# Relu attention with paired logits, narrow context and GpSimd normalising, and two head groups side by side

## The chip, the cores and the metric

The kernel runs on one core of one Trainium2 chip. The metric is the device time of one execution, in microseconds. Before the change it took 1068.56 us, the median of three runs (1066.96 to 1070.91). The engines have their names in the profile: PE is TensorE (matmuls; PEld is its weight load), DVE is VectorE, ACT is ScalarE, POOL is GpSimd, SP is SyncE.

## The reference, cut to what matters

A layer on 128 sequences of 128 tokens with a width of 64, in three steps, each added to the stream `h`. The first builds a graph over equal tokens and averages embeddings by it. The second, which most of the change touches, is causal attention without softmax:

```
xn = layernorm(h)
q, k, v = xn @ Wq.T, xn @ Wk.T, xn @ Wv.T
logits = einsum('bld,bmd->blm', q, k);  logits[m > l] = 0
attn = relu(logits) / max(l, 1)
h = h + (attn @ v) @ Wo.T
```

The third is attention with 4 heads of width 16 and 4 experts each, with softmax over 128 tokens (which needs the maximum of each row), a gate, a feed-forward and two more layer norms:

```
sx = layernorm(h) @ hl_w + hl_b;  q (4 experts), k, v = sx @ wq, wk, wv
att = softmax(4 * q @ k.T + causal);  out = gate-weighted sum over experts of att @ v
h = h + ffn(out + residual)
```

All arithmetic is f32, except matmuls that find the row maxima, which are bf16.

## The kernel before, in words

There are three blocks of code one after the other, with a barrier between them: `token_graph` (up to about 150 us), `relu_attention` (150 to 252 us) and `head_attention` with the feed-forward (to the end). Each engine has its own program in a block, and semaphores order them. `H_all` holds the whole stream with the tokens in the partitions. The batches go in groups of four (GB = 4), 32 groups.

In the relu attention `rounds_out` writes the order out by hand: a round handles a pair of groups (u = 0 and 1) at each of its stages, and a stage with a larger lateness works on an older pair. There are 16 pairs. Of each group:

- VectorE normalises it: `norm` calls `LayerNorm.apply` (line 481), four tensor_scalar of 128x64 (line 485). It may run two groups ahead of the turns (`xn` has two buffers).
- TensorE turns it (line 591), two transposes in which two batches lie side by side, so that rows 0 to 63 hold the features of one batch and rows 64 to 127 those of the other. It projects (lines 597, 600) with the product of query and key weights and that of value and output weights, each laid out twice on the diagonal.
- ScalarE copies the turned input (`turned`, line 565), the queries (`queries`, line 572) and the values (`values`, line 579) out of PSUM. Line 572 writes the two batches of a pair into a block diagonal tile `ubd`, whose rest is zero (a GpSimd memset, line 519).
- TensorE forms the logits (line 607): one matmul on all 128 rows gives two batches of 128 columns each, 256 columns, thanks to the zeros. Group u uses bank 4+u.
- VectorE applies relu and the causal mask (`attend`, line 532), 128x512 at once.
- TensorE multiplies by the values (`context`, line 615): for each batch 128 columns, of which 64 are its own and 64 the other batch's.
- VectorE scales by 1/max(l,1) and adds to the stream (`store`, line 541), four operations of 128x64. A round later it takes the statistics of the next layer norm (line 493).

TensorE's order in a round is logits, turn, project, context, where the logits, the turns and the projections belong to three successive pairs.

In the head attention every group needs, before its scores, a turn, keys, values and queries in two halves (lines 971 to 996), and ScalarE empties each of these from PSUM (lines 894, 898, 906). Steady groups do it two groups ahead, between the scores of others. The first two groups are done before the loop, one after the other:

```
turn(0, 0); keys(0, 0); values(0, 0)
wait k 1; query(0, 0, 0); wait q 1; query(0, 0, 1); wait q 2
turn(1, 1); wait v 1; keys(1, 1); values(1, 1)
wait k 2; query(1, 1, 0); wait q 3; query(1, 1, 1)
```

All of it goes through banks 0 and 1 (values through 2 and 3), so that each step waits until ScalarE has emptied the one before. Then come the row maxima of group 0 (lines 1010, 1011, reduced by VectorE at line 774), which go by DMA into the queries (line 688), and the loop over groups (`periods`).

## Time and profile before

| | us |
|---|---|
| median of three runs | 1068.56 |
| profiled execution, own time | 1067.72 |
| span of its trace | 1065.8 |
| PE busy | 980.7 (92%) |
| PEld busy | 641.9 (60%) |
| DVE busy | 840.3 (79%) |
| ACT busy | 519.9 (49%) |
| POOL busy | 261.0 (24%) |

The mean granted TensorE clock is 0.931 of full speed (2.4 GHz); by stretches it is either 1.00 or 0.50 (1.2 GHz). Engines overlap, so the shares do not add up; a stage is limited by the engine that never waits in it. The share of an engine over the whole span says little about a stage. The ends of matmuls in the records are modelled, so the spacing of their starts tells more than their length. An f32 matmul stands in the records as two (x16 for eight matmuls).

### The profile page before, as it was taken

To read this page: it belongs to the slowest core of one execution; us is meant where nothing else is said; L and a number is where in the kernel's file an instruction comes from. 1 tells how busy PE (TensorE), PEld (TensorE's weight loads), DVE (VectorE), ACT (ScalarE), POOL (GpSimd) and SP (SyncE) were. 2 spreads that over 40 slices of the span, in tenths; PEclk is the share of its full clock that TensorE was granted. 3 is DMA by queue.
4 is the path that set the end of the run, shared out by engine and by line. 5 is a ranking of instruction groups with operands and counts; after the bars stand their busy time and mean duration, and the time that the engine had idled before them with its cause. 6 is when DMAs were issued, how large, how long until landed. Compare 5 with 4: busy or idle time off the path is not lost.

```text
span 1065.8 us, 25338 instructions
## 1 busy us (share of the span) xinstructions
PE 980.7 (92%) x8958; PEld 641.9 (60%) x8958; DVE 840.3 (79%) x2654; ACT 519.9 (49%) x946; POOL 261.0 (24%) x340
## 2 busy tenths in 40 slices
PE   4898979995799999999999999999999999968885
PEld 4898869994355555555555555555555555425554
DVE  3899989996377888888888888888888887736875
ACT  0111134452255655655665555565555656536663
POOL 0121210002004223322422332232232233242443
PEclk9956669996599999999999999999999999979998
DMA  3333300000000000000000000000000000000112
GB/s 105 111 97 102 106 4 2 1 2 10 11 19 17 14 14 22 13 14 22 14 13 14 22 14 13 23 13 13 16 20 13 14 22 14 3 1 21 40 49 52
DMA packets 52583, 29.02 MB, mean 27 GB/s; under 512 B 41682, under 2 KB 44130, under 8 KB 52466
## 3 DMA queue, kind: packets, MB, share of 16 engines
q1 hardware_dynamic: 39922, 20.76, 7.8%
q10 hardware_dynamic: 12544, 6.71, 2.3%
q8 instruction: 73, 1.20, 0.5%
q14 instruction: 44, 0.36, 0.1%
HBM read 13.80 MB, written 4.19 MB: 17 GB/s over the span
## 4 chain that ended last, share of the span: by engine, by line
PE 67%; DVE 3%; issue 2%; POOL 2%; ACT 1%; SPq 0%; DMA 0%; POOLq 0%; ACTq 0%
PE bank L1022 13%; PE bank L1034 12%; PE bank L1041 10%; PE bank L1010 9%; PE bank L996 7%; PE bank L1026 3%; PE bank L1011 3%; PE bank L978 2%; POOL c_qk L1206 2%; PE bank L986 2%; PE bank L1340 2%; PE bank L1354 1%; PE bank L1333 1%; DVE c_qk L1226 1%; PE bank L971 1%
## 5 line engine op out<-in xcount | busy, mean ns | idle before, releaser
L920 ACT ACTIVATE c_p<-bank 128x1024 f32<-128x1024 f32 x256 | 248.2, 1021 | 251.8 <-PE bank L1026 251.8
L774 DVE TENSOR_REDUCE c_nmax<-bank 128x4 f32<-128x512 f32 (+3 forms) x512 | 226.5, 485 | 61.5 <-PE bank L1011 59.5
L714 POOL TENSOR_TENSOR c_oz<-c_oz,c_gs 128x256 f32<-128x256 f32 x128 | 78.2, 642 | 496.7 <-DVE c_gs L816 496.7
L1022 PE MATMUL bank<-c_qk 32*128 32x512 f32 x1024 | 146.9, 643 | 0.4 <-DMA c_qk<-c_nmax_t 0.4
L1010 PE MATMUL bank<-c_kbd,c_qk 128*128 128x512 bf16 (+3 forms) x512 | 140.5, 315 | 1.2 <-DVE c_nmax L774 0.6
L1034 PE MATMUL bank<-c_p,c_v 128*32 128x512 f32 x1024 | 136.4, 604 | 4.0 <-ACT c_p L920 3.9
L1041 PE MATMUL bank<-w_sel,c_om 128*128 128x84 f32 x1024 | 137.4, 277 | 0.8 <-DVE c_om L783 0.8
L1041 PEld LDWEIGHTS bank<-w_sel,c_om 128*128 128x128 f32 x1024 | 124.1, 191 | 18.1 <-DVE c_om L783 1.7
L1022 PEld LDWEIGHTS bank<-c_qk 32*128 32x128 f32 x1024 | 40.2, 183 | 107.2 <-ACT c_qk L906 50.3
L783 DVE TENSOR_TENSOR c_om<-bank,c_live 128x512 f32<-128x512 f32 x128 | 88.2, 689 | 18.5 <-PE bank L1034 12.1
L906 ACT ACTIVATE c_qk<-bank,w_b_q 128x512 f32<-128x512 f32 x128 | 80.9, 683 | 36.2 <-PE bank L996 36.2
L1011 PE MATMUL bank<-w_tri,w_onehot 128*128 128x128 bf16 x512 | 96.3, 220 | 0.0
L1010 PEld LDWEIGHTS bank<-c_kbd,c_qk 128*128 128x128 bf16 x512 | 50.1, 98 | 60.2 <-issue 31.9
L1026 PEld LDWEIGHTS bank<-w_onehot,w_low 32*128 32x128 bf16 x2048 | 43.4, 93 | 69.8 <-issue 69.8
L303 ACT ACTIVATE a_xt<-bank,a_inv 128x128 f32<-128x128 f32 x64 | 18.4, 367 | 125.1 <-POOL a_inv L202 50.9
L996 PE MATMUL bank<-c_xt,w_q 64*128 64x256 f32 x512 | 76.5, 419 | 2.8 <-ACT c_qk L906 2.7
L795 DVE TENSOR_TENSOR c_oz<-bank,c_rs 128x320 f32<-128x320 f32 x128 | 62.9, 491 | 4.4
L337 PE MATMUL bank<-a_pe_rows,a_rel 128*128 128x65 f32 x256 | 54.2, 382 | 2.4 <-DVE a_rel L246 2.4
L996 PEld LDWEIGHTS bank<-c_xt,w_q 64*128 64x128 f32 x512 | 46.4, 194 | 12.6 <-ACT c_qk L906 4.2
L337 PEld LDWEIGHTS bank<-a_pe_rows,a_rel 128*128 128x128 f32 x256 | 52.4, 302 | 2.4 <-issue 2.4
L792 DVE RECIPROCAL c_rs<-bank 128x16 f32<-128x16 f32 x128 | 33.0, 257 | 25.2 <-PE bank L1041 24.3
L1026 PE MATMUL bank<-w_onehot,w_low 32*128 32x128 bf16 x2048 | 51.7, 215 | 0.0
(176 smaller groups left out, 1574.2 us busy)
## 6 DMA issues: line engine op xcount, KB each, us to landing
c_kbd<-c_qk SPq DMA_DIRECT2D x128, 64.0 KB, 2.0
a_id_rows<-in_x SPq DMA_DIRECT2D x16, 256.0 KB, 3.3
a_id_rows<-in_x ACTq DMA_DIRECT2D x16, 256.0 KB, 3.4
c_qk<-c_nmax_t SPq DMA_DIRECT2D x256, 4.0 KB
out_h<-c_qk SPq DMA_DIRECT2D x16, 256.0 KB, 2.6
a_pe_rows<-in_table SPq DMA_DIRECT2D x64, 32.0 KB, 2.4
a_pe_rows<-in_table ACTq DMA_DIRECT2D x64, 32.0 KB, 2.2
cst<-in_consts SPq DMA_DIRECT2D x1, 642.0 KB, 4.3
```

The source lines that it names most:

```text
L337: m = pe.matmul(ps[u][:, q * 66:q * 66 + H + 1], rel[:, s, q, :], pe_rows[:, s, q, :], start=True, stop=True)
L774: i = dve.tensor_reduce(nmax[:, u, b // 2, :, b % 2, a], MB[(3 * b + j) % 2][:, at:at + NH * w] .rearrange("p (n w) -> p n w", n=NH), X, A ...
L783: dve.tensor_tensor(om[:, b % 2].rearrange("p e (a s) -> p a e s", a=NBLK), OB.rearrange("p (a e s) -> p a e s", a=NBLK, e=NE), live[:, q ...
L906: i = act.activation(Q[:, q].rearrange("p b (a e s) -> p e b a s", a=NBLK, e=NE)[:, e].rearrange("p (k r) a s -> p k r a s", r=2), pair(0, ...
L920: act.activation(P[:, b % 2, 2 * h:2 * h + 2, :].rearrange("p n c -> p (n c)"), banks[:, 2 * h * 512:(2 * h + 2) * 512], ACT.Exp).then_inc ...
L996: m = pe.matmul(ps[r][:, k * 2 * T:(k + 1) * 2 * T], w_q[rows, 2 * half + k, :], xt[rows, q % 2, :], start=True, stop=True)
L1010: pe.matmul(o, x[:, 1::2], k[:, :, 1::2], start=(at == 0), stop=False, skip_group_check=True)
L1011: m = pe.matmul(o[:, :, a * BLK:w], onehot[:], tri[:], start=False, stop=True, skip_group_check=True)
L1022: pe.matmul(ps[n], K[r, q, b, :], Q[r, q, b, :], start=True, stop=False, skip_group_check=True)
L1026: m = pe.matmul(ps[n][:, a * T:(a + 1) * T], low[r, a, :], onehot[r, :], start=False, stop=True, skip_group_check=True)
L1034: m = pe.matmul(OB[32 * n:32 * n + 32, :], V[:, q, b, n, :], P[:, b % 2, n, :], start=True, stop=True)
L1041: m = pe.matmul(ZB[:, e * Z_COLS:(e + 1) * Z_COLS], om[:, b % 2, e, :], sel[:, e, :], start=True, stop=True)
```

## The change

In the relu attention:

- GpSimd normalises. The new `apply_by_groups` does a group with two tensor_tensor of 128x256, subtract and multiply, with mean and reciprocal deviation broadcast, and a wait on its own semaphore between them. The memset of `ubd` goes.
- The queries are copied by one activation of 128x256 into a plain tile `qt`. The logits are matmuls of 64 rows and 128 columns: for each pair of batches one on rows 0 to 63 into bank 4 and one on rows 64 to 127 into bank 5. Both groups of a round share the two banks: each has half the columns of both. So the first mask waits for the logits of both groups, and the logits of the next round for both masks.
- The mask reads two banks at once and takes the triangle from a tile `keep`, in which it stands twice.
- The context takes only the batch's own 64 columns of the values, and a group's four results lie together, so that one operation of 128x256 stores them.

In the head attention the first two groups are interleaved, the second on banks 6 and 7 (values as before), on TensorE and on ScalarE.

```diff
+    def apply_by_groups(self, pool, out, x, g, steps):
+        c = slice(g * GB, (g + 1) * GB)
+        pool.wait_ge(self.S["rstd"], g * GB // self.CHUNK + 1)
+
+        def each(t):
+            return t[:, c].rearrange("p (b o) -> p b o", o=1).to_broadcast([T, GB, H])
+        pool.tensor_tensor(out, x[:, c, :], each(self.mean), ALU.subtract).then_inc(steps, 1)
+        pool.wait_ge(steps, g + 1)
+        return pool.tensor_tensor(out, out, each(self.rstd), ALU.mult)
...
             @block.gpsimd
             def _(pool):
-                pool.memset(ubd[:], 0.0).then_inc(S["zeroed"], 1)
                 ffn_weights.zeros(pool)
+                def norm(it, g, u, s):
+                    at_least(pool, S["ps_xt"], g - 1)
+                    ln.apply_by_groups(pool, xn[:, u], H_all, g, S["apart"]).then_inc(S["xn"], 1)
+
+                rounds_out(NG // 2, [(0, norm)])
...
                 def attend(it, g, u, s):
-                    dve.wait_ge(S["ps_l"], g + 1)
+                    dve.wait_ge(S["ps_l"], g - u + 2)
                     at_least(dve, S["ps_c"], g - 1)
...
-                    for q in range(GB):
-                        o = (q % 2) * H
-                        i = dve.scalar_tensor_tensor(H_all[:, bass.ds(g * GB + q, 1), :], c[:, q:q + 1, o:o + H],
-                                                     cst[:, C_RC:C_RC + 1], H_all[:, bass.ds(g * GB + q, 1), :],
-                                                     ALU.mult, ALU.add)
-                    i.then_inc(S["h"], 1)
+                    h = H_all[:, g * GB:(g + 1) * GB, :].rearrange("p b c -> p (b c)")
+                    dve.scalar_tensor_tensor(h, ps[6 + u][:, 0:GB * H], cst[:, C_RC:C_RC + 1], h, ALU.mult, ALU.add).then_inc(S["h"], 1)
...
-                rounds_out(NG // 2, [(3, attend), (0, norm), (4, statistics), (3, store)])
+                rounds_out(NG // 2, [(3, attend), (4, statistics), (3, store)])
...
-                    for k in range(2):
-                        r = slice(k * H, (k + 1) * H)
-                        i = act.activation(ubd[r, s, :, k * T:(k + 1) * T],
-                                           ps[2 + u][r, 0:2 * T].rearrange("p (a b) -> p a b", a=2), ACT.Copy)
-                    i.then_inc(S["u"], 1)
+                    act.activation(qt[:, s].rearrange("p a b -> p (a b)"), ps[2 + u][:, 0:2 * T], ACT.Copy).then_inc(S["u"], 1)
...
                 def logits(it, g, u, s):
                     pe.wait_ge(S["u"], g + 1)
-                    at_least(pe, S["att"], g - 1)
+                    at_least(pe, S["att"], g - u)
                     for p in range(2):
-                        m = pe.matmul(ps[4 + u][:, p * 2 * T:(p + 1) * 2 * T], xt[:, s, p, :], ubd[:, s, p, :], start=True, stop=True)
+                        for k in range(2):
+                            r = slice(k * H, (k + 1) * H)
+                            m = pe.matmul(ps[4 + k][:, (2 * u + p) * T:(2 * u + p + 1) * T], xt[r, s, p, :], qt[r, s, p, :], start=True, stop=True)
...
-                        m = pe.matmul(ps[6 + u][:, q * 128:(q + 1) * 128], att[:, u, q, :], val[:, s, q // 2, :], start=True, stop=True)
+                        m = pe.matmul(ps[6 + u][:, q * H:(q + 1) * H], att[:, u, 2 * (q % 2) + q // 2, :], val[:, s, q // 2, (q % 2) * H:(q % 2 + 1) * H], start=True, stop=True)
...
                 for f in range(2):
-                    turned(f, f)
-                    keys(f, f)
-                    query(f, f, 0)
-                    query(f, f, 1)
+                    turned(f, f, 6 * f)
+                for f in range(2):
+                    keys(f, f, 6 * f)
+                for f in range(2):
+                    for half in range(2):
+                        query(f, f, half, 6 * half)
...
                 turn(0, 0)
+                turn(1, 1, 6)
                 keys(0, 0)
                 values(0, 0)
+                keys(1, 1, 6)
                 pe.wait_ge(S["k"], 1)
                 query(0, 0, 0)
+                pe.wait_ge(S["k"], 2)
+                query(0, 0, 1, 6)
+                pe.wait_ge(S["v"], 1)
+                values(1, 1)
                 pe.wait_ge(S["q"], 1)
-                query(0, 0, 1)
+                query(1, 1, 0)
                 pe.wait_ge(S["q"], 2)
-                turn(1, 1)
...
+                query(1, 1, 1, 6)
```

What this does to the order of instructions is seen at two places. The first is a steady round of the relu attention on VectorE, before: the masks (`b_att`), then normalising (`b_xn`), statistics and stores.

```order
L532 SCALAR_TENSOR_TENSOR b_att<-bank,cst 128x512 [waits b_ps_c,b_ps_l] x2
L485 TENSOR_SCALAR b_xn<-h_all,b_ln_mean,b_ln_rstd 128x64 [waits b_ln_rstd,b_ps_xt]
L485 TENSOR_SCALAR b_xn<-h_all,b_ln_mean,b_ln_rstd 128x64 x3
L485 TENSOR_SCALAR b_xn<-h_all,b_ln_mean,b_ln_rstd 128x64 [waits b_ln_rstd,b_ps_xt]
L485 TENSOR_SCALAR b_xn<-h_all,b_ln_mean,b_ln_rstd 128x64 x3
L493 BN_STATS stats<-h_all 128x6 [waits b_h]
L493 BN_STATS stats<-h_all 128x6 x3
```

After the change the same place on VectorE reads:

```order
L558 SCALAR_TENSOR_TENSOR h_all<-bank,cst,h_all 128x256 [waits b_ps_c] x2
L551 SCALAR_TENSOR_TENSOR b_att<-bank,b_keep 128x512 [waits b_ps_c,b_ps_l] x2
L504 BN_STATS stats<-h_all 128x6 [waits b_h]
L504 BN_STATS stats<-h_all 128x6 x3
L504 BN_STATS stats<-h_all 128x6 [waits b_h]
```

The eight normalising operations are gone from between the masks and the statistics, and the stores are two. The second place is TensorE ahead of the head attention's loop, before: turn (`c_xn`), keys (`w_k`), queries (`w_q`) and values (`w_v`) of the second group.

```order
L996 MATMUL bank<-c_xt,w_q 128x256 [waits c_k]
L996 MATMUL bank<-c_xt,w_q 128x256 x3
L996 MATMUL bank<-c_xt,w_q 128x256 [waits c_q]
L996 MATMUL bank<-c_xt,w_q 128x256 x3
L971 MATMUL bank<-cst,c_xn 128x128 [waits c_xn,c_q]
L971 MATMUL bank<-cst,c_xn 128x128
L978 MATMUL bank<-c_xt,w_k 128x256 [waits c_xt,c_v]
L978 MATMUL bank<-c_xt,w_k 128x256
L986 MATMUL bank<-w_v,c_xt 128x64 x4
L996 MATMUL bank<-c_xt,w_q 128x256 [waits c_k]
```

After the change TensorE has there:

```order
L991 MATMUL bank<-c_xt,w_k 128x256 [waits c_xt]
L991 MATMUL bank<-c_xt,w_k 128x256
L1009 MATMUL bank<-c_xt,w_q 128x256 [waits c_k]
L1009 MATMUL bank<-c_xt,w_q 128x256 x3
L1009 MATMUL bank<-c_xt,w_q 128x256 [waits c_k]
L1009 MATMUL bank<-c_xt,w_q 128x256 x3
L999 MATMUL bank<-w_v,c_xt 128x64 [waits c_v]
L999 MATMUL bank<-w_v,c_xt 128x64 x3
L1009 MATMUL bank<-c_xt,w_q 128x256 [waits c_q]
```

The second group's keys now stand before the first group's queries, and a query block waits for the queries of the block before the last instead of the last.

## Rows read from the trace of the kernel before

**Rows 1.** Windows: us, busy us (instructions) by engine, PEclk, DMA share

```profile
58.00:86.00 28.00, 27.77 (x130) 26.96 (x129) 27.34 (x139) 3.42 (x12) 5.51 (x8) 0.50 0.42 105
156.00:160.00 4.00, 4.00 (x19) 3.28 (x18) 1.22 (x5) 2.12 (x7) 0.00 (x0) 0.76 0.04 2
180.00:236.00 56.00, 56.00 (x395) 52.47 (x394) 55.60 (x271) 26.47 (x78) 0.00 (x0) 1.00 0.01 1
258.00:277.00 19.00, 13.85 (x68) 9.44 (x66) 2.99 (x14) 5.93 (x10) 0.00 (x0) 0.50 0.12 28
972.00:1040.00 68.00, 58.48 (x315) 37.67 (x315) 54.27 (x149) 46.13 (x93) 29.19 (x23) 1.00 0.17 43
```

**Rows 2.** Timeline, PE, one attention round: start us, us, engine, line

```profile
177.68 0.60 PE L591 MATMUL bank<-cst,b_xn 128*128 128x128 f32 x4
179.88 1.95 PE L615 MATMUL bank<-b_val,b_att 128*128 128x128 f32 x16
181.66 1.89 PE L607 MATMUL bank<-b_ubd,b_xt 128*128 128x256 f32 x8
183.39 0.27 PE L591 MATMUL bank<-cst,b_xn 128*128 128x128 f32 x1
```

**Rows 3.** Timeline, DVE, the same round

```profile
178.49 1.87 DVE L485 TENSOR_SCALAR b_xn<-h_all,b_ln_mean,b_ln_rstd 128x64 f32<-128x64 f32 x8
180.28 1.10 DVE L493 BATCH_NORM_STATS2 stats<-h_all 128x6 f32<-128x64 f32 x8
181.30 1.61 DVE L541 SCALAR_TENSOR_TENSOR h_all<-bank,cst,h_all 128x64 f32<-128x64 f32 x8
```

**Rows 4.** Timeline, PE, in the token stage

```profile
49.40 1.08 PE L337 MATMUL bank<-a_pe_rows,a_rel 128*128 128x65 f32 x8
50.32 0.56 PE L343 MATMUL bank<-cst,a_sq 128*128 128x1 f32 x4
50.74 1.14 PE L359 MATMUL bank<-a_w_in,a_xt 128*128 128x128 f32 x8
```

**Rows 5.** Timeline, PE, head attention: 64-row matmuls between full ones

```profile
402.95 0.94 PE L1041 MATMUL bank<-w_sel,c_om 128*128 128x84 f32 x7
403.82 1.14 PE L996 MATMUL bank<-c_xt,w_q 64*128 64x256 f32 x8
404.89 0.34 PE L1010 MATMUL bank<-c_kbd,c_qk 128*128 128x384 bf16 x1
...
419.99 0.66 PE L986 MATMUL bank<-w_v,c_xt 64*128 64x64 f32 x8
420.58 0.29 PE L1010 MATMUL bank<-c_kbd,c_qk 128*128 128x256 bf16 x1
```

**Rows 6.** Line 714, GpSimd: duration min/median/max in ns, first and last start

```profile
L714 POOL TENSOR_TENSOR c_oz<-c_oz,c_gs x128: 639/642/647, 320.4 to 949.3; 128x256 f32<-128x256 f32 x128
```

**Rows 7.** Timeline, start of the relu attention

```profile
150.02 1.80 POOL L519 MEMSET b_ubd<- 128x2048 f32 x1 [5.47 <-POOLq L177]
155.43 1.06 PE L597 MATMUL bank<-b_xt,w_qk 128*128 128x256 f32 x2
```

**Rows 8.** Timeline, DVE, end of the relu attention

```profile
247.58 1.61 DVE L541 SCALAR_TENSOR_TENSOR h_all<-bank,cst,h_all 128x64 f32<-128x64 f32 x8
249.11 1.10 DVE L493 BATCH_NORM_STATS2 stats<-h_all 128x6 f32<-128x64 f32 x8
```

**Rows 9.** Chain that ended last, before the head attention loop

```profile
261.67 1.91 PE bank L996 x8
263.60 1.27 ACT c_qk L906 x2
268.36 0.70 PE bank L971 x2
270.84 0.75 PE bank L986 x8
277.14 0.54 PE bank L1010
```

More of the change, by code:

```diff
@@ L494, in gather_stats, with relu_attention @@
     return i
-def relu_attention(nc, ins, M, ps, W, ln, ln_next, ffn_weights):
+def relu_attention(nc, ins, M, banks, ps, W, ln, ln_next, ffn_weights):
     H_all, cst = M["H"], M["cst"]
@@ L891, in _, with turned, keys, query @@
             def _(act):
-                def turned(f, q):
+                def turned(f, q, bank=0):
                     act.wait_ge(S["ps_xt"], f + 1)
-                    act.activation(xt[:, q % 2, :], ps[0][:, 0:2 * T], ACT.Copy).then_inc(S["xt"], 1)
-                def keys(f, q):
+                    act.activation(xt[:, q % 2, :], ps[bank][:, 0:2 * T], ACT.Copy).then_inc(S["xt"], 1)
+                def keys(f, q, bank=0):
                     act.wait_ge(S["ps_k"], f + 1)
                     act.activation(K[:, q].rearrange("p (k r) t -> p r k t", r=2),
-                                   pair(0, slice(0, 2 * T)).rearrange("p r (k t) -> p r k t", k=2),
+                                   pair(bank, slice(0, 2 * T)).rearrange("p r (k t) -> p r k t", k=2),
                                    ACT.Identity, bias=b_k[:]).then_inc(S["k"], 1)
-                def query(f, q, half):
+                def query(f, q, half, bank=0):
                     act.wait_ge(S["ps_q"], 2 * f + half + 1)
@@ L906, in query @@
                         i = act.activation(Q[:, q].rearrange("p b (a e s) -> p e b a s", a=NBLK, e=NE)[:, e].rearrange("p (k r) a s -> p k r a s", r=2),
-                                           pair(0, slice(k * 2 * T, (k + 1) * 2 * T)).rearrange("p r (k a s) -> p k r a s", k=2, a=NBLK),
+                                           pair(bank, slice(k * 2 * T, (k + 1) * 2 * T)).rearrange("p r (k a s) -> p k r a s", k=2, a=NBLK),
                                            ACT.Identity, bias=b_q[:, e:e + 1])
@@ L967, in _, with turn, keys @@
             def _(pe):
-                def turn(f, q):
+                def turn(f, q, bank=0):
                     pe.wait_ge(S["xn"], f + 1)
                     for k in range(2):
-                        m = pe.transpose(ps[0][:, k * T:(k + 1) * T], xn[:, q % 2, 2 * k:2 * k + 2, :].rearrange("p b c -> p (b c)"), ident)
+                        m = pe.transpose(ps[bank][:, k * T:(k + 1) * T], xn[:, q % 2, 2 * k:2 * k + 2, :].rearrange("p b c -> p (b c)"), ident)
                     m.then_inc(S["ps_xt"], 1)
-                def keys(f, q):
+                def keys(f, q, bank=0):
                     pe.wait_ge(S["xt"], f + 1)
@@ L977, in keys @@
                         rows = slice(r * H, (r + 1) * H)
-                        m = pe.matmul(ps[r][:, 0:2 * T], w_k[rows, :], xt[rows, q % 2, :], start=True, stop=True)
+                        m = pe.matmul(ps[bank + r][:, 0:2 * T], w_k[rows, :], xt[rows, q % 2, :], start=True, stop=True)
                     m.then_inc(S["ps_k"], 1)
@@ L990, in values, with query @@
                     m.then_inc(S["ps_v"], 1)
-                def query(f, q, half):
+                def query(f, q, half, bank=0):
                     for k in range(2):
@@ L995, in query @@
                             rows = slice(r * H, (r + 1) * H)
-                            m = pe.matmul(ps[r][:, k * 2 * T:(k + 1) * 2 * T], w_q[rows, 2 * half + k, :], xt[rows, q % 2, :], start=True, stop=True)
+                            m = pe.matmul(ps[bank + r][:, k * 2 * T:(k + 1) * 2 * T], w_q[rows, 2 * half + k, :], xt[rows, q % 2, :], start=True, stop=True)
                     m.then_inc(S["ps_q"], 1)
```

29 lines of the change are left out of this document (11 added, 18 removed).

## The prediction

> **What bounds the kernel now.** I first read the windows of the whole core. In the middle of the relu attention (180 to 236 us) TensorE is busy 56.00 of 56 us at full clock and VectorE 55.60 of 56; ScalarE has half its time free and GpSimd all of it [rows 1]. Two engines are full at once, so a relief of either alone brings nothing. Then the timeline of one round, which handles two groups of four batches. On TensorE it runs from 177.68 to 183.39, 5.71 us: turns and projections 2.20 (to 179.88), context 1.78 (to 181.66), logits 1.73 [rows 2]. A matmul of f32 is two passes in the trace (x16 for eight matmuls); a pass of 128 columns is 1.78/16 = 0.111 us apart from the next, one of 256 columns 1.73/8 = 0.216. On VectorE the same round is normalising 1.79, statistics 1.02, stores 8 x 0.19 = 1.52 [rows 3], and the rest of 5.71, about 1.37, is the two masks. Last comes the chain that ended last, between the attention and the loop of the head attention: from 261.67 to 277.14 it goes back and forth between one TensorE step and the ScalarE step that empties the one bank pair they share [rows 9].
>
> **Relu attention, VectorE.** Normalising leaves it (-1.79). Eight stores of 64 elements become two of 256: bounded by 0.19 (64 elements, rows 3) and 0.68 (the mask of 512, 1.37/2), I take 0.39 each, 0.78. The round is then 1.37 + 1.02 + 0.78 = 3.2 us: no bound any more. The two copies of the mask run ahead of the first logits and cost nothing.
>
> **Relu attention, TensorE.** The question is what the narrower matmuls cost.
>
> Context goes from 128 to 64 columns at the same count, 16 passes with 128 columns of weights each. The token stage has both neighbours: eight passes of 65 columns from 49.40 to 50.32, 0.115 each, and four of 1 column from 50.32 to 50.74, 0.105 each [rows 4]. They are no faster than 128 columns, 0.111: the weight load sets the pace. So context stays at 1.78 and I count 0.
>
> Logits go from 8 passes of 256 columns on all rows to 16 passes of 128 columns on 64 rows, in pairs on the two halves of the rows. The head attention has such pairs: eight records of 256 columns from 403.82 to 404.89, 1.07, which is four steps of 0.216 and 0.21 more; eight of 64 columns from 419.99 to 420.58, 0.59, four steps of 0.111 and 0.15 more. So the pairs run side by side. Seven full passes from 402.95 would end their spacing at 403.73, and the pair starts at 403.82: 0.09 to change over [rows 5]. Logits: 8 pair steps x 0.111 + 0.21 + 0.09 = 1.19 against 1.73, saved 0.54 a round. Both ends: 0.60 with the smaller overhead of 0.15, and -0.05 if pairs did not overlap (16 x 0.111 = 1.78).
>
> The Trainium skill has rules for both. TensorEngine Tiling (Array Packing), Instruction Overhead, says that a matmul has some 60 cycles of overhead and that one column takes as long as 60; by it context at 64 columns would take about half of its 128-column time. Rows 4 disagree where 128 f32 weight columns are loaded for each pass, and the measurement decides. The same page, Key Properties, says that a change of tiling mode drains TensorE, which speaks against this change, since each round now changes twice; rows 5 agree, with 0.09 and about 0.1 to 0.2 us, and the sum holds them.
>
> The round is 5.71 - 0.54 = 5.17. Fifteen rounds of logits after the first: -8.1.
>
> **New waits.** The first mask of a round now waits for the logits of both groups, because both groups share the two banks. Behind it on VectorE are the other mask, the statistics and the stores; TensorE's context waits for the masks, but 2.2 us of turns and projections stand ahead of it, against 1.37 of masks. Only the last round has none, where I add 0.4. The next logits wait for both masks, over about 2.3 us before. ScalarE has one activation less a group.
>
> **GpSimd.** Each group has two tensor_tensor of 128x256 with a wait between. The same engine does that shape with a broadcast in 0.64 [rows 6]; two and handing over are 1.4 to 1.5, a round 2.9, in 5.17. It runs a round ahead of the turns, so it is hidden. At the start it is not: the first four groups are turned before the first projection. VectorE had the fourth so early that projections began at 155.43 although a memset of 1.80 ran beside it [rows 7]; GpSimd, from 150.7, ends the fourth at 150.7 + 4 x 1.45 = 156.5, and the projection comes near 156.9: +1.4. The clock rises within 156 to 160 (mean 0.76, rows 1); if it rises later for the thinner start, 0 to 1.5 more. I take +2.0.
>
> **End of the stage.** Eight stores from 247.58 to 249.11 [rows 8] become two: -0.8. Relu attention: -8.1 + 0.4 + 2.0 - 0.8 = -6.5.
>
> **First two head groups.** From 261.67 to 277.14 the chain is 15.47 us [rows 9]. With the second group on banks 6 and 7 and the order interleaved, every ScalarE step gets other TensorE work beside it. Off the chain go three pairs of query activations (3 x 1.27) and one copy of xt (about 0.4) with their handovers, the second turn (0.70), which fits where TensorE waits for the first xt, and the ends of matmuls that nobody then waits for: a query block is 1.91 to its end, but four pair steps at half clock (0.50 from 258 to 277, rows 1), 4 x 0.43 = 1.71, to the next one's start. What is left is 4 x 1.71, keys of two such steps and a change of mode, about 1.0, and values 0.75, together 8.6, so -6.9. Is something else late? The activations are 1.27 a block under 1.71 of matmul, so no. The diagonal's DMAs wait for keys only, which come earlier. VectorE is free there. The maxima, their DMAs and the first scores follow in the old order and move as one piece. Bounds: -5, if a hand-over shows at each block, and -9, if the denser work raises the clock from 0.50 before the maxima.
>
> **Sum.** -6.5 - 6.9 = -13.4. The profiled execution took 1067.72 (span 1065.8), 0.84 under the median 1068.56. So 1054.3 against the profile and 1055 against the median.
>
> **Rivals.**
> - *The clock falls (the slower side).* TensorE streams fewer columns a round for the same weight loads. At 58 to 86 us, with matmuls of 65 and 1 column, it is recorded busy 27.77 of 28 us and is granted 0.50 [rows 1]. If the relu attention lost its clock, a round would take 10.3 instead of 5.17. Each such round costs 5.2, so from three rounds on the kernel is slower than before; at eight, 1055 + 41 = 1096. Against it: the final feed-forward is busy only 58.48 of 68 us and keeps 1.00 [rows 1], and projections, turns and paired logits still stream their full columns.
> - *Context at half price.* If a pass took its time from its columns alone, the 16 passes of 64 would be 0.056 apart, another 0.9 a round, x 16 = 14: 1041. Rows 4 are against it, at the same weight size. (It is what the Trainium skill's Instruction Overhead, above, would give.)
> - *Pairs don't overlap* with 128 columns: logits save nothing, 1055 + 8.6 = 1063. Rows 5 have pairs of 64 and of 256 columns overlapping, 128 lies between.
> - *GpSimd becomes the bound.* It shares the turn's path, and needs over 1.3 us for an operation to pass 5.17; at 1.45 the round is 5.9, and the total 1055 + 15 x 0.7 = 1066. Rows 6 never go over 0.647, with VectorE busy beside it, though on other operands.
> - *The clock rises early* in the two head groups: 1051 to 1053.
>
> **How the numbers follow.** Forecast (1051 to 1059) 72%, early clock 8% (its lower end), context at half 3%, pairs alone 5%, GpSimd 4%, clock falls 8%. The range 1047 to 1063 leaves out the clock's fall, the half-price context and most of GpSimd. Faster by over 0.5% (under 1063.2; less is no change that this kernel's runs can tell): 0.88. Within 0.5%: 0.05. Slower: 0.07.
>
> **What would show it.** In the profile after: context passes still 0.111 apart; logits from first to next turn about 1.2 us; rounds of 5.2 with TensorE full and VectorE with 2 us idle in each; GpSimd operations of 0.64 to 0.8; the attention's projections beginning near 157; the first maxima matmul at about 264 instead of 277.14, half of the difference from each part. It is wrong if TensorE waits for GpSimd's xn in steady rounds, if the granted clock shows under 1.00 in the middle of the attention, or if the maxima start less than 5 us closer to the stage's first turn than before.

## The result, and the profile after

The changed kernel takes 1052.81 us, the median of four runs (1051.21 to 1054.19). The kernel before took 1069.74 in the same batch (1066.96 to 1073.26). The ratio is 0.984, with an interval of 0.9805 to 0.9874: 17 us faster. The profiled execution took 1051.21 us (span 1049.2; before 1065.8).

To see where the 16.6 us between the two spans went, I cut both traces at the same instructions: the first ScalarE instruction of the relu attention (149.44 after, 150.03 before), its first and last logits block, VectorE's first normalising operation of the head attention (244.46, before 252.17), and there the first turn, the first maxima matmul and the first scores. Every number below is a difference of two starts; the last row ends with the span.

| stretch, us | before | after | difference | forecast |
|---|---|---|---|---|
| token stage (same code) | 150.03 | 149.44 | -0.59 | 0 |
| attention: start to first logits | 8.36 | 9.84 | +1.48 | +2.0 |
| first to last logits | 85.63 | 77.73 | -7.90 | -8.1 |
| last logits to end of the attention | 8.15 | 7.45 | -0.70 | -0.4 |
| to the first turn of the head attention | 5.43 | 5.43 | 0 | 0 |
| first turn to first maxima | 19.47 | 11.22 | -8.25 | -6.9 |
| first maxima to first scores | 9.59 | 8.88 | -0.71 | 0 |
| first scores to the end | 779.11 | 779.20 | +0.09 | 0 |

The first part of the page of the changed kernel, busy time of each engine over the span: TensorE and VectorE both have less to do, GpSimd has more.

```profile
PE 965.8 (92%) x9086; PEld 633.7 (60%) x9086; DVE 802.6 (76%) x2432; ACT 506.5 (48%) x914; POOL 298.4 (28%) x403
```

**The middle of the attention.** The windows of the changed kernel (us, busy us and instructions by engine, PEclk, DMA share, GB/s), to lay beside the same stretch of [rows 1]: TensorE is still full at full clock, but VectorE has fallen from 55.60 to 39.31 of 56, and GpSimd has come up from nothing to 21.92.

```profile
180.00:236.00 56.00, 56.00 (x522) 52.80 (x522) 39.31 (x150) 20.13 (x66) 21.92 (x36) 1.00 0.01 2
```

The timeline of one round, TensorE of the changed kernel, to lay beside [rows 2]:

```profile
197.14 0.66 PE L600 MATMUL bank<-cst,b_xn 128*128 128x128 f32 x4
...
199.39 1.90 PE L626 MATMUL bank<-b_val,b_att 128*128 128x64 f32 x16
...
201.22 1.16 PE L618 MATMUL bank<-b_qt,b_xt 64*128 64x128 f32 x16
...
202.31 0.66 PE L600 MATMUL bank<-cst,b_xn 128*128 128x128 f32 x4
```

Turns and projections take 2.25 (199.39 - 197.14; before 2.20), context 1.83 (before 1.78), logits 1.09 (before 1.73). Their sum is the round: 5.17 against 5.71. VectorE and GpSimd in the same round, to lay beside [rows 3]:

```profile
197.26 1.29 DVE L551 SCALAR_TENSOR_TENSOR b_att<-bank,b_keep 128x512 f32<-128x512 f32 x2 [0.62 <-PE bank L618]
...
197.66 0.61 POOL L495 TENSOR_TENSOR b_xn<-h_all,b_ln_mean 128x256 f32<-128x256 f32 x1 [2.60 <-PE bank L600]
...
198.35 0.61 POOL L497 TENSOR_TENSOR b_xn<-b_xn,b_ln_rstd 128x256 f32<-128x256 f32 x1
...
198.47 1.10 DVE L504 BATCH_NORM_STATS2 stats<-h_all 128x6 f32<-128x64 f32 x8
...
200.43 0.48 DVE L558 SCALAR_TENSOR_TENSOR h_all<-bank,cst,h_all 128x256 f32<-128x256 f32 x1 [0.87 <-PE bank L626]
```

VectorE's masks and its stores now wait for TensorE first (the brackets); the statistics, which stand behind the masks, do not. The waits of the changed kernel from 155 to 235 us (us in total, times, longest) say the same of the other engines: all wait for TensorE, and it waits once, at the start.

```profile
ACT b_qt L583 <- PE bank L609: 52.6, 31, 3.8
POOL b_xn L495 <- PE bank L600: 34.8, 13, 3.8
DVE b_att L551 <- PE bank L618: 19.9, 15, 11.3
DVE h_all L558 <- PE bank L626: 15.0, 22, 1.8
...
PE bank L600 <- POOL b_xn L497: 0.6, 1, 0.6
```

**The start of the attention.** Timeline of the changed kernel, to lay beside [rows 7]. GpSimd begins at 150.10 and needs 1.26 a group, and TensorE waits 0.57 for each turn after the first; the projections begin 6.29 after the stage's start, before 5.40.

```profile
150.10 0.61 POOL L495 TENSOR_TENSOR b_xn<-h_all,b_ln_mean 128x256 f32<-128x256 f32 x1 [0.18 <-ACT b_ln_rstd L479]
...
152.72 0.69 PE L600 MATMUL bank<-cst,b_xn 128*128 128x128 f32 x2 [0.57 <-POOL b_xn L497]
...
155.73 1.06 PE L606 MATMUL bank<-b_xt,w_qk 128*128 128x256 f32 x2
...
159.28 1.75 PE L618 MATMUL bank<-b_qt,b_xt 64*128 64x128 f32 x16
```

The window 156 to 160 had a mean granted clock of 0.76 before [rows 1]; now it is 0.50 throughout:

```profile
156.00:160.00 4.00, 4.00 (x18) 3.40 (x19) 0.00 (x0) 1.00 (x4) 1.64 (x3) 0.50 0.03 2
```

**The first two head groups.** The chain that ended last in the changed kernel (start us, us, what), to lay beside [rows 9]: from 249.89 to 261.19 it does not leave TensorE. The ScalarE steps of 1.27 are gone from it. The turn of the second group now stands right behind the first (both together 1.19 from 249.89), where TensorE before waited for ScalarE's copy of the first (0.70 for one turn, then 0.47 of waiting).

```profile
249.89 1.19 PE bank L984 x4
251.09 1.19 PE bank L991 x4
...
253.96 1.04 PE bank L991 x4
255.00 3.35 PE bank L1009 x16
258.35 0.81 PE bank L999 x6
259.16 2.03 PE bank L1009 x16
261.19 0.34 PE bank L1023
```

The first pair of query blocks takes 3.35, the second 2.03. The windows say why: the granted clock rose from 0.50 to 1.00 between them. It stayed at 1.00 up to 269.5, was 0.50 once more from 270 to 273, around the first scores, and 1.00 from there on. Before, it was 0.50 from 258 to 277 [rows 1], and the last row here, of the kernel before, shows that it still was until 291.

```profile
258.00:259.50 1.50, 1.50 (x14) 1.50 (x13) 0.30 (x2) 1.06 (x3) 0.00 (x0) 0.50 0.36 87
259.50:262.00 2.50, 2.41 (x22) 1.70 (x18) 0.57 (x2) 1.86 (x4) 0.00 (x0) 0.99 0.11 26
```

```profile
277.00:291.00 14.00, 11.56 (x65) 5.08 (x64) 8.50 (x21) 3.32 (x5) 0.00 (x0) 0.50 0.01 1
```

### The profile page after: what moved, and what is told of

It reads as the page before. It is cut to its first block, busy times and chain, and to the rows that moved or that the text cites. A ratio compares the mean times of both kernels' runs of the same rounds, so it can differ in the third digit from the quotient of the medians.

```text
span 1049.2 us, 25401 instructions
## 1 busy us (share of the span) xinstructions
PE 965.8 (92%) x9086; PEld 633.7 (60%) x9086; DVE 802.6 (76%) x2432; ACT 506.5 (48%) x914; POOL 298.4 (28%) x403
## 4 chain that ended last, share of the span: by engine, by line
PE 67%; DVE 3%; issue 2%; POOL 2%; ACT 1%; SPq 0%; DMA 0%; POOLq 0%; ACTq 0%
PE bank L1035 13%; PE bank L1047 12%; PE bank L1054 10%; PE bank L1023 9%; PE bank L1009 7%; PE bank L1039 3%; PE bank L1024 3%; PE bank L991 2%; POOL c_qk L1218 2%; PE bank L999 2%; PE bank L1352 2%; PE bank L1366 1%; PE bank L1345 1%; DVE c_qk L1238 1%; PE bank L984 1%
## 5 line engine op out<-in xcount | busy, mean ns | idle before, releaser
L1023 PE MATMUL bank<-c_kbd,c_qk 128*128 128x512 bf16 (+3 forms) x512 | 138.1, 310 | 2.6 <-DVE c_nmax L785 2.6
L1009 PE MATMUL bank<-c_xt,w_q 64*128 64x256 f32 x512 | 74.2, 410 | 0.0
L202 POOL TENSOR_TENSOR a_inv<-a_inv,cst 128x2 f32<-128x2 f32 x32 | 22.2, 692 | 115.8 <-DVE a_inv L272 115.8
```

The source lines that it names most:

```text
L1009: m = pe.matmul(ps[bank + r][:, k * 2 * T:(k + 1) * 2 * T], w_q[rows, 2 * half + k, :], xt[rows, q % 2, :], start=True, stop=True)
L1023: pe.matmul(o, x[:, 1::2], k[:, :, 1::2], start=(at == 0), stop=False, skip_group_check=True)
```

## The experiments

Twelve runs in three batches. The kernel before took 1071.74, 1071.84 and 1071.69 in them. The table has the median, the ratio to before with its interval, and the stretches of each profiled execution as above. The token stage, whose code is the same everywhere, took 148.8 to 154.6 us in these profiles. That is a noise of some 6 us in a single execution, so I compare stretches, not spans. The medians move by less, but still by 2 us for the same kernel (1052.81, and 1054.96 as after_again, over the 1054 that I had set it as its upper end), so a difference of 2 or 3 us between medians says nothing here. The time from the first scores to the end is not in the table: it is 779.1 to 779.6 us, but 778.0 to 778.1 in context_wide, logits_by_half and memset_later. In the changed kernel the short stretch at 0.50 around 270 us reaches 3 us behind the first scores; in these three it is over before them or does not come.

| kernel | median | ratio | first logits | round | attention | to turn | turn to maxima | to scores |
|---|---|---|---|---|---|---|---|---|
| before | | | 8.36 | 5.709 | 102.14 | 5.43 | 19.47 | 9.59 |
| changed | 1052.81 | 0.984 [0.9805, 0.9874] | 9.84 | 5.169 | 95.02 | 5.43 | 11.22 | 8.88 |
| attention_only | 1063.46 | 0.992 [0.9893, 0.9946] | 9.71 | 5.169 | 94.71 | 5.43 | 19.47 | 9.32 |
| groups_only | 1061.82 | 0.9913 [0.9888, 0.9938] | 8.57 | 5.709 | 102.34 | 5.59 | 11.38 | 8.89 |
| logits_full_rows | 1064.63 | 0.9926 [0.9897, 0.9955] | 10.69 | 5.709 | 103.72 | 5.60 | 11.60 | 8.89 |
| norm_on_vector | 1051.16 | 0.9813 [0.9779, 0.9847] | 8.44 | 5.169 | 93.43 | 5.43 | 11.00 | 8.90 |
| context_wide | 1056.08 | 0.9871 [0.9837, 0.9905] | 9.56 | 5.222 | 95.54 | 5.43 | 10.40 | 8.88 |
| logits_by_half | 1054.78 | 0.9852 [0.9828, 0.9876] | 9.83 | 5.269 | 96.69 | 5.43 | 10.82 | 8.98 |
| gpsimd_doubled | 1064.19 | 0.993 [0.9909, 0.995] | 15.35 | 5.558 | 104.12 | 5.43 | 10.94 | 8.89 |
| memset_later | 1048.79 | 0.9799 [0.9769, 0.9829] | 9.27 | 5.169 | 94.27 | 1.04 | 11.29 | 8.88 |
| after_again | 1054.96 | 0.9849 [0.9824, 0.9875] | 9.85 | 5.169 | 94.85 | 5.43 | 11.02 | 8.89 |
| first_on_vector | 1052.76 | 0.9829 [0.9803, 0.9856] | 8.44 | 5.169 | 93.44 | 5.43 | 10.94 | 8.89 |
| norm_vector_memset | 1048.33 | 0.9785 [0.9759, 0.9811] | 8.44 | 5.169 | 93.43 | 1.04 | 11.45 | 8.89 |
| both | 1049.53 | 0.9798 [0.9772, 0.9824] | 8.44 | 5.169 | 93.45 | 1.04 | 11.41 | 8.89 |

### The two parts alone

attention_only has `head_attention` of before and the rest changed; groups_only has `relu_attention` of before and the rest changed.

```diff
--- attention_only: the first two head groups one after the other again
-                for f in range(2):
-                    turned(f, f, 6 * f)
-                for f in range(2):
-                    keys(f, f, 6 * f)
+                for f in range(2):
+                    turned(f, f)
+                    keys(f, f)
+                    query(f, f, 0)
+                    query(f, f, 1)
...
```

(The helpers and TensorE's order, which go back in the same way, are left out here.)

> Only the relu attention is changed; the first two head groups run one after the other as before. Theory (the two parts are separate and add up): the relu attention is 95.0 us long as in the changed kernel (102.1 before), and from the first turn of the head attention to the first maxima matmul stay 19.5 us at half clock. Time about 7 us under before, 1062 to 1063. Rival (the early clock and the shorter stage depend on each other, for instance because the head groups start warmer after a shorter stage): the stretch to the maxima is under 18.5 us here too.

> Only the first two head groups are interleaved; the relu attention is as before. Theory: the relu attention 102.1 us, first turn to first maxima 11.2 to 12.6 us (11.2 if the clock rises inside it, as in the changed kernel, 12.6 if not), maxima to first scores 8.9 to 9.6. Time 7 to 9 us under before, about 1060 to 1062. Rival (the interleaving gains only with the other part): under 5 us.

By stretches the attention alone gives 102.14 - 94.71 = 7.4, and the groups alone 8.1 from turn to maxima and 0.7 behind it, 8.8. Together that is 16.2; the changed kernel has 7.1 + 9.0 = 16.1. The parts add up and neither needs the other.

They also settle whose the early clock is. Windows of attention_only, then of groups_only, over the query blocks:

```profile
260.00:267.00 7.00, 4.00 (x18) 2.62 (x19) 0.00 (x0) 2.67 (x5) 0.00 (x0) 0.50 0.05 12
267.00:274.00 7.00, 5.60 (x27) 3.31 (x26) 0.51 (x3) 2.61 (x5) 0.00 (x0) 0.50 0.15 37
```

```profile
262.00:268.00 6.00, 6.00 (x36) 5.82 (x38) 2.45 (x11) 2.17 (x4) 0.00 (x0) 0.50 0.16 40
268.00:274.00 6.00, 5.23 (x41) 4.04 (x39) 2.17 (x6) 4.50 (x8) 0.00 (x0) 0.84 0.21 51
```

With the groups one after the other TensorE is busy 9.60 of 14 us and its clock stays at 0.50. Interleaved it is busy 6.00 of 6 us, and after that the clock is granted in full, inside the stretch. All twelve profiles with interleaved groups show 10.4 to 11.6 from turn to maxima, the two without it 19.47. Not all of the step from 291 to 259.5 us is the interleaving's, though: in attention_only, whose maxima begin at 273.23, the clock is 0.50 from 268 to 275.8 and 1.00 from 276, which is sooner behind its maxima than before (277.07 and 291). That is too late for the query blocks, and shows only as 9.32 instead of 9.59 from maxima to scores; why it differs from the kernel before is open.

### Is it TensorE alone that bounds the round?

logits_full_rows keeps everything of the change but the logits, which go back to full rows, 256 columns, a bank and a mask for each group, and the block diagonal tile (with its zeroing on GpSimd and two query copies).

```diff
-                        for k in range(2):
-                            r = slice(k * H, (k + 1) * H)
-                            m = pe.matmul(ps[4 + k][:, (2 * u + p) * T:(2 * u + p + 1) * T], xt[r, s, p, :], qt[r, s, p, :], start=True, stop=True)
+                        m = pe.matmul(ps[4 + u][:, p * 2 * T:(p + 1) * 2 * T], xt[:, s, p, :], ubd[:, s, p, :], start=True, stop=True)
...
```

> The changed kernel with logits, mask and query copies as before (block diagonal tile, matmuls of 256 columns on all rows, each group its own bank); GpSimd normalises, context of 64 columns, one store per group, head groups interleaved. Theory (TensorE bounds the round by itself): a round is 5.71 us as before although VectorE has 2.5 us less work, the relu attention is 102 to 104 us, the time 8 to 9 us over the changed kernel, about 1061. Rival (VectorE was the bound, so its relief brings the gain): rounds near 5.2 and a time like the changed kernel's.

The round is 5.709, that of before to the last digit, although VectorE is down to 35.91 of 56 us. Its window:

```profile
180.00:236.00 56.00, 56.00 (x394) 52.47 (x394) 35.91 (x126) 26.64 (x79) 23.14 (x39) 1.00 0.00 1
```

So relieving VectorE alone brings nothing, and the narrow context neither. (The first logits come at 10.69, 0.85 later than in the changed kernel: GpSimd zeroes the tile before it normalises.) TensorE of the same kernel shows where the narrow context goes:

```profile
197.19 1.90 PE L629 MATMUL bank<-b_val,b_att 128*128 128x64 f32 x16
198.92 1.95 PE L621 MATMUL bank<-b_ubd,b_xt 128*128 128x256 f32 x8
200.70 0.60 PE L605 MATMUL bank<-cst,b_xn 128*128 128x128 f32 x4
```

Context is 1.73 (before 1.78) and logits 1.78 (before 1.73): 3.51 both times.

norm_on_vector does the opposite: VectorE normalises all groups as before, the rest is the change.

```diff
-                rounds_out(NG // 2, [(0, norm)])
-                rounds_out(NG // 2, [(3, attend), (4, statistics), (3, store)])
+                rounds_out(NG // 2, [(3, attend), (0, norm), (4, statistics), (3, store)])
...
```

> The changed kernel with normalising on VectorE as before (four operations of 128x64 a group, between masks and statistics); GpSimd idle there. VectorE's round is then 1.37 + 1.79 + 1.02 + 0.9 = 5.1 us, and 1 us more in every fourth round for the moments. Theory (paired logits need a VectorE under 5.17, and with the two wide stores it is about there even without GpSimd): rounds 5.2 to 5.5, start shorter by 1 to 2 us because VectorE normalises the first four groups faster than GpSimd, time within 3 us of the changed kernel. Rival (GpSimd's part is what makes the gain): rounds 5.7, time 8 us over the changed kernel.

The round is 5.169, as with GpSimd, with VectorE busy 53.45 of 56 us:

```profile
180.00:236.00 56.00, 56.00 (x523) 52.83 (x522) 53.45 (x228) 20.21 (x66) 0.00 (x0) 1.00 0.01 2
```

By this window VectorE works 4.93 us a round (53.45/56 of 5.169), under 5.17. The merged stores, 0.38 to 0.39 apart where two follow each other, cost 0.77 a round instead of 8 x 0.19 = 1.52. With the old stores and the normalising, VectorE would have about 4.93 + 0.75 = 5.7 us a round, over 5.17; with the old stores and GpSimd normalising, about 39.31/56 of 5.17 plus 0.75, 4.4. Both are estimates from these rows, and neither kernel was run. So the paired logits are needed (logits_full_rows), and VectorE needs one relief: the merged stores are enough (shown), and by the estimate so would moving the normalising to GpSimd have been. Beside the merged stores the move costs 1.4 us at the start (first logits at 9.84 instead of 8.44) and gives nothing later.

### Context and order of the halves

context_wide multiplies by 128 columns of the values again and picks the own 64 in the store (two operations of 128x128).

```diff
-m = pe.matmul(ps[6 + u][:, q * H:(q + 1) * H], att[...], val[:, s, q // 2, (q % 2) * H:(q % 2 + 1) * H], ...)
+m = pe.matmul(ps[6 + u][:, q * 128:(q + 1) * 128], att[...], val[:, s, q // 2, :], ...)
...
```

> The changed kernel with the context on 128 columns as before (64 of them unused; results in two strided stores of 128x128 a group instead of one of 128x256). Theory (an f32 pass with 128 weight columns is paced by the load): context passes stay 0.111 us apart, the round 5.17, the time that of the changed kernel within 1 us. Rival (64 columns do save TensorE something): the round grows by up to 0.9 us, the time by up to 14.

```profile
202.46 1.95 PE L629 MATMUL bank<-b_val,b_att 128*128 128x128 f32 x16
204.34 1.16 PE L621 MATMUL bank<-b_qt,b_xt 64*128 64x128 f32 x16
```

Context is 1.88 instead of 1.83 and the round 5.222 instead of 5.169. Halving the columns is worth 0.05 a round, 0.8 us over the 15 rounds from the first logits to the last, and not the 14 of half price. (The median, 1056.08 from runs of 1052.64 to 1059.26, is too spread to tell 1 us.) The Trainium skill, TensorEngine Tiling (Array Packing), Instruction Overhead, would have given about half the price for 64 columns; these rows disagree, with 128 columns of f32 weights loaded for each pass, and they decide.

logits_by_half gives both matmuls of one half of the rows, then both of the other.

```diff
-                    for p in range(2):
-                        for k in range(2):
+                    for k in range(2):
+                        for p in range(2):
```

> The changed kernel with a group's four logits matmuls in the order rows 0-63, 0-63, 64-127, 64-127 instead of alternating. Theory (two matmuls overlap only when neighbours in the program stand on different halves of the rows): passes on the same half go one after the other, only those at the change of half overlap, so a round grows from 5.17 by 0.4 to 0.7 us and the time by 6 to 11. Rival (halves have queues of their own and overlap in any order): the round stays 5.17.

```profile
201.41 1.26 PE L618 MATMUL bank<-b_qt,b_xt 64*128 64x128 f32 x16
202.61 0.66 PE L600 MATMUL bank<-cst,b_xn 128*128 128x128 f32 x4
```

Logits are 1.20 instead of 1.09, the round 0.10 longer. That is far from 1.78, the price of 16 passes 0.111 apart. So the halves run side by side even when four passes of one half come in a row. I had expected the order to matter more; how TensorE keeps the two halves going at once in this order is not shown by these runs.

### How close is GpSimd?

gpsimd_doubled adds two more operations of the same shape to each group (plus and minus the mean, which cancel).

```diff
         pool.tensor_tensor(out, x[:, c, :], each(self.mean), ALU.subtract).then_inc(steps, 1)
-        pool.wait_ge(steps, g + 1)
+        pool.wait_ge(steps, 3 * g + 1)
+        pool.tensor_tensor(out, out, each(self.mean), ALU.add).then_inc(steps, 1)
+        pool.wait_ge(steps, 3 * g + 2)
+        pool.tensor_tensor(out, out, each(self.mean), ALU.subtract).then_inc(steps, 1)
+        pool.wait_ge(steps, 3 * g + 3)
```

> The changed kernel with two more GpSimd operations of 128x256 a group (the mean is added and subtracted again). GpSimd has 4 x 0.63 + 3 short waits = 2.6 us a group, 5.2 a round. Theory (GpSimd is hidden until its round passes TensorE's 5.17): rounds 5.2 to 5.5, TensorE now waits for the normalised tile, start longer by 4 to 5 us, time 5 to 10 us over the changed kernel. Rival (GpSimd already costs something in the steady rounds): rounds over 6.

Now TensorE waits for it in the steady rounds, which in the changed kernel it never did. Waits of this kernel from 180 to 236 us, and its window:

```profile
PE bank L604 <- POOL b_xn L501: 1.0, 5, 0.3
```

```profile
180.00:236.00 56.00, 54.98 (x499) 50.13 (x500) 37.36 (x134) 19.66 (x64) 49.94 (x83) 1.00 0.01 2
```

A group of four operations takes 2.64 (turns at 157.93, 160.57, 163.21), two 5.28, over 5.17: the rounds grow to 5.3 to 5.6 and the first logits come 5.5 later. As a bound GpSimd works as the rival said; the change needs 2.5 of its time in each 5.17 us.

### The start of the head attention

The first turn there comes 5.43 after VectorE begins to normalise, before and after. GpSimd zeroes the keys' tile at the same moment, and right behind it that of the values. Timeline of the changed kernel:

```profile
244.42 3.51 POOL L715 MEMSET c_kbd<- 128x4096 f32 x1 [18.28 <-POOLq L525]
244.46 5.88 DVE L485 TENSOR_SCALAR c_xn<-h_all,c_ln_mean,c_ln_rstd 128x64 f32<-128x64 f32 x8 [0.93 <-PEq L525]
247.87 1.92 POOL L716 MEMSET c_v<- 128x2048 f32 x1
```

memset_later puts both zeroings behind the first two normalised groups; the keys reach the tile by DMA only later (from 253.10 in the changed kernel).

```diff
+                pool.wait_ge(S["xn"], 2)
                 pool.memset(Kbd[:], 0.0).then_inc(S["zeroed"], 1)
```

> The changed kernel, but GpSimd waits with the two memsets at the start of the head attention (3.5 and 1.9 us) until VectorE has normalised the first two groups. In both traces VectorE's first four normalising operations there take 5.4 us beside the memsets and about 1 us elsewhere. Theory (a memset of GpSimd holds VectorE's two-port copies back, and this is on the path): the first turn comes 4.3 us earlier, and so do the maxima, unless the diagonal's DMAs, which wait for the memset, are late (they would have 2 us to spare). Time 3 to 4.5 us under the changed kernel, about 1049. Rival (the first normalising waits for something else, or the diagonal becomes late): under 1 us.

```profile
245.57 1.87 DVE L485 TENSOR_SCALAR c_xn<-h_all,c_ln_mean,c_ln_rstd 128x64 f32<-128x64 f32 x8 [0.93 <-PEq L525]
...
246.60 0.69 PE L985 MATMUL bank<-cst,c_xn 128*128 128x128 f32 x2 [4.54 <-DVE c_xn L485]
...
247.50 3.51 POOL L716 MEMSET c_kbd<- 128x4096 f32 x1 [20.26 <-DVE c_xn L485]
...
250.11 1.18 DVE L778 TENSOR_SCALAR c_live<-c_qk 128x512 f32<-128x512 f32 x1 [2.67 <-ACT c_qk L910]
```

The same eight operations take 1.87 instead of 5.88, and the first turn comes 1.04 after their start instead of 5.43. In the changed kernel the first three operations end with the keys' zeroing (at 247.98 to 248.05), and the fourth, for which the turn waits, only with that of the values (at 249.84). So the 4.4 us are of both zeroings together; no run moved one alone. The first zeroing now meets another tensor_scalar, line 778, which takes 1.18 where its median is 0.44, and VectorE once waits 2.1 for the values' tile. Neither is on the path: maxima to scores stay at 8.88.

### Together

after_again is the changed kernel itself, for the third batch. first_on_vector lets VectorE normalise the first four groups and GpSimd the other 28. norm_vector_memset is norm_on_vector with memset_later, both is first_on_vector with memset_later.

```diff
--- first_on_vector
+                for g in range(4):
+                    at_least(dve, S["ps_xt"], g - 1)
+                    ln.apply(dve, xn[:, g % 2], H_all, g).then_inc(S["xn0"], 1)
...
                 def norm(it, g, u, s):
+                    if g < 4:
+                        return
...
-                    pe.wait_ge(S["xn"], g + 1)
+                    pe.wait_ge(S["xn0"] if g < 4 else S["xn"], g + 1 if g < 4 else g - 3)
```

> The changed kernel itself, in five rounds, as the yardstick of this batch. Expected: 1052.5 us (1050 to 1054), 0.984 of the kernel before, spread with the length of the token stage (148.8 to 154.5 us in the profiles so far, code unchanged).

> VectorE normalises the first four groups of the attention and GpSimd the other 28. Theory (GpSimd only costs at the start, where it normalises group by group while TensorE waits): the first logits come 1.4 us earlier than in the changed kernel (at 8.4 us of the stage instead of 9.8), the rounds stay at 5.17, and the time is about 1051, 1.5 below the changed kernel. Rival (the later start is due to something else, the transposes' hand-over or the clock that rises late): the first logits stay at 9.6 to 9.8 us and the time at 1052.5.

> VectorE normalises all groups of the attention, and the zeroing of the keys' tile in the last stage waits until the first two groups there are normalised. Theory (the two are independent: one is worth 1.4 us at the start of the attention, the other 4.4 at the start of the last stage): 5.8 below the changed kernel, about 1047, with rounds of 5.17 and 1.0 us to the first transpose. Rival (with the zeroing later, GpSimd's later zeroing of the values and keys holds up the first scores): the gap from the first maxima to the first scores grows past 8.9 us and eats 2 to 4 of it: 1049 to 1051.

> VectorE normalises the first four groups of the attention, GpSimd the other 28, and the zeroing of the keys' tile in the last stage waits until the first two groups there are normalised. Theory: the same 5.8 below the changed kernel as with all groups on VectorE, about 1047, since after the start it makes no difference which engine normalises. Rival (GpSimd's part in the rounds still costs through the port it shares with VectorE): 0.5 to 1 us more than with all groups on VectorE.

first_on_vector, timeline of its start (the stage begins at 150.87): the projections come 4.88 after it instead of 6.29, and the first logits at 8.44.

```profile
151.55 3.66 DVE L485 TENSOR_SCALAR b_xn<-h_all,b_ln_mean,b_ln_rstd 128x64 f32<-128x64 f32 x16 [0.25 <-ACT b_ln_rstd L479]
...
155.75 1.06 PE L611 MATMUL bank<-b_xt,w_qk 128*128 128x256 f32 x2
```

Both theories hold by stretches: 1.4 at the start of the attention, 4.4 at the start of the head attention, and nothing given back from maxima to scores (8.89). But the later zeroings give back 0.4 from turn to maxima: 11.45 and 11.41, against 11.00 and 10.94 in norm_on_vector and first_on_vector. In the changed kernel both groups are normalised when the first turn begins, and the keys follow 1.16 behind it (251.05); in memset_later the first turn no longer waits for the second group, whose turn comes 0.2 after TensorE is free, and the keys follow 1.51 behind the first turn (248.11 after 246.60). The stretches of both and of norm_vector_memset agree within 0.04, so GpSimd's part in the rounds costs nothing and saves nothing; their medians, 1049.53 and 1048.33, lie within the noise of the token stage, and so does the step from the changed kernel to first_on_vector. The lowest median is that of norm_vector_memset, though not clear of memset_later (1048.79) and both: 1048.33, 0.9785 [0.9759, 0.9811] of before, against 1054.96 for the changed kernel in the same batch. Of the 6.6 between them the stretches account for 1.4 + 4.4 - 0.4 = 5.4. Every one of its runs is faster than every one of the changed kernel's. It beats both kernels, with VectorE normalising as it did before.

## Why the prediction was right

Forecast 1055 (1047 to 1063), measured 1052.81. The forecast gain was 13.4 and the spans show 16.6. Of the 3.2 between them 2.1 are in the first two head groups, 0.6 in the attention and 0.6 in the token stage, which the change does not touch. Step by step:

- **Two engines full, and what relieves them: half right.** It holds that relieving VectorE alone brings nothing (logits_full_rows, 5.709). That VectorE needed both the merged stores and the move to GpSimd was implied, and is wrong: the stores suffice (norm_on_vector, 5.169). I added up 3.2 us with both and never the sum with the stores alone.
- **Logits 1.19: the size was off by 0.1, the sum not.** They take 1.09. The rest of what the change of mode costs appears in the spacing ahead of and behind them, 0.05 more in the context and 0.05 in the turns, which I had left as they were. The round is 5.17, as forecast.
- **Context 0: right.** context_wide puts it at 0.05 a round, logits_full_rows at nothing.
- **Masks that wait for both groups: right in the rounds, too dear in the last.** I added 0.4; from the last logits to the last context matmul it is 3.68 against 3.59, 0.1. The end stores gave 0.8, as forecast (4.56 from there to the stage's end before, 3.77 after).
- **GpSimd 1.4 to 1.5 a group, projections +1.4, first logits +2.0.** An operation takes 0.61 (forecast 0.64 to 0.8), a group 1.26, and it began at 150.10, not 150.7. The projections come 0.9 later. Then the clock rose later too: 0.50 in 156 to 160, before 0.76. First logits +1.5 in all: the mechanism as written, its term a quarter too large.
- **Stores 0.39: right.** A record lasts 0.48, but two in a row start 0.38 to 0.39 apart, and I had taken the old ones by their spacing too. They are off the path. VectorE's round, with 3.2 forecast, has 1.5 us idle in it by the window (16.69 of 56) where I wrote 2.
- **First two head groups -6.9: the step that was mis-sized.** I counted four query blocks at half clock, 4 x 1.71. The first two take 3.41 (254.63 to 258.04 in the timeline of TensorE), as counted, the second two 2.33, because the clock rises at about 259.5. That is 1.08 of the 1.35 between 8.25 and 6.9. Most of the rest is my starting point: the chain has the first query block at 261.67, the timeline of TensorE its first matmul at 261.35. And the maxima, shortened by the same clock, give 0.71 more. So -9.0 in all, which is the end of the bounds that I had given to a clock that rises before the maxima.
- **The rival "the clock rises early" took place,** with a time of 1051 to 1053, and I had given it 8%. The time, 1052.81, lies in this rival's range and in that of the likeliest case (1051 to 1059), so the time alone does not tell them apart; the traces do. That the time fits the forecast's likeliest case is in this respect luck. The case that I called the likeliest, with the clock at 0.50 until the maxima, is not what the changed kernel shows. What I should have weighed was in [rows 1]: the clock was 0.50 in a stretch with TensorE busy 13.85 of 19 us, and interleaving removes just those gaps.
- **The clock's fall in the attention did not come:** 1.00 in the window 180 to 236. The 0.50 at 58 to 86 us with TensorE recorded busy throughout is not explained by these runs. Half-price context, pairs one after the other and GpSimd as the bound are each refuted by a run above.
- **First maxima near 264:** at 261.12, 16 us closer; half of it from each part, as said (8.25 and 7.7 with the token stage).

## What to carry to other kernels

When two engines are full in a round, cut one at a time on the chip: here merging four small stores was enough relief for VectorE, and moving a whole operation to a free engine beside it brought nothing and cost 1.4 us at the start. Where one piece of work goes back and forth between two engines through one pair of banks, a second, independent piece on other banks fills the time in which each waits for the other; count the gain at both clock levels, since closing TensorE's gaps can also bring its clock back sooner. And look at what an idle engine does at the start of a stage: two zeroings that nobody needed yet cost 4.4 us by standing in VectorE's way, as much as half of the head groups' gain.

## What the runs showed of the hardware

A GpSimd memset stops VectorE's tensor_scalar. Line 485 of the changed kernel from 243 to 262 us, duration in ns as least, median and most:

```profile
L485 DVE TENSOR_SCALAR c_xn<-h_all,c_ln_mean,c_ln_rstd x12: 296/906/3516, 244.5 to 255.8; 128x64 f32<-128x64 f32 x12
```

The longest, 3516 ns, is as long as the memset beside it (3.51); with GpSimd idle, in memset_later, one lasts 0.30 to 0.31. It is not shared time: the operation, begun 0.05 behind the memset, ends 0.05 behind it. In norm_vector_memset a tensor_scalar of 128x512, begun at 249.55 within the keys' memset, ends at 252.47, behind that of the values (which ends at 252.19): 2.93 us, where the median of this line is 0.45:

```profile
249.55 2.93 DVE L777 TENSOR_SCALAR c_live<-c_qk 128x512 f32<-128x512 f32 x1 [2.67 <-ACT c_qk L909]
```

The Trainium skill, SBUF — State Buffer, Who interferes with whom, calls this an exclusive lock on the port pair that the two engines share, held for a whole instruction; the trace agrees, 3.516 against 3.51. The masks and stores, which read PSUM, are not stretched beside GpSimd's tensor_tensor (1.29 for two masks, 0.48 a store, and 0.61 for GpSimd). One operation of the statistics with two inputs in SBUF is stretched when it meets one, to 0.63, against 0.21 in norm_on_vector, where GpSimd is idle:

```profile
204.79 0.67 POOL L497 TENSOR_TENSOR b_xn<-b_xn,b_ln_rstd 128x256 f32<-128x256 f32 x1
204.90 0.63 DVE L466 TENSOR_TENSOR c_ln_apart<-stats 128x32 f32<-128x32 f32 x1
```

Not expected either: 64-row matmuls on the two halves of the rows overlap almost as well in either order that was run (1.09 and 1.20 us for 16 passes that would take 1.78 one after the other, an estimate from 0.111 a pass), and TensorE's clock came back at about 259.5 instead of 291 us. In every kernel that closed the gaps there it came back before the first maxima, in the two that did not only behind them (attention_only at about 276, with maxima at 273.23).
